# Bias loads on another queue, weight scales matrix by matrix, and a later out product in an eight-core hybrid block

**Profile.** The page is one execution under the profiler, slowest core; times in us unless marked ns, Lnnn a source line. Parts: engine busy times, 40 slices in busy tenths (PEclk is TensorE's granted clock), DMA queues, the critical chain, the costliest instruction groups (busy, mean ns, idle before and its releaser), DMA issues. The chain is left out here.

```text
span 459.8 us, 8760 instructions; the slowest of 8 cores (454.3 to 459.8 us)
## 1 busy us (share of the span) xinstructions
PE 362.7 (79%) x3089; PEld 235.2 (51%) x3089; DVE 366.3 (80%) x715; ACT 277.7 (60%) x602; POOL 199.8 (43%) x282
## 2 busy tenths in 40 slices
PE   0919878796667679999878896795597799999965
PEld 0515554545564346666555554453255566666643
DVE  1396879898868888999988988854898799999861
ACT  2232254534468768888797559747759767775631
POOL 2250434526144666776584335342135334563220
PEclk9967799999756989999998898677989999999996
DMA  7930000000000000000000000000000000000000
GB/s 180 233 80 2 0 3 1 3 2 1 2 0 0 2 1 1 1 2 0 2 1 1 0 2 0 2 0 0 2 0 19 7 23 3 25 23 24 24 24 24
DMA packets 9614, 8.31 MB, mean 18 GB/s; under 512 B 1873, under 2 KB 9314, under 8 KB 9570
## 3 DMA queue, kind: packets, MB, share of 16 engines
q1 hardware_dynamic: 9570, 7.74, 6.4%
HBM read 5.64 MB, written 2.10 MB: 17 GB/s over the span
## 5 line engine op out<-in xcount | busy, mean ns | idle before, releaser
L1204 PE MATMUL banks<-gateT,f_xT 128*128 128x192 f16 (+1 forms) x384 | 75.8, 349 | 30.2 <-ACT f_xT L1305 30.2
L1142 POOL TENSOR_TENSOR f_t<-f_t,f_inverse 128x960 f32<-128x960 f32 (+2 forms) x38 | 60.7, 1597 | 87.0 <-DVE f_inverse L1564 86.8
L1204 PEld LDWEIGHTS banks<-gateT,f_xT 128*128 128x128 f16 x384 | 36.7, 107 | 61.1 <-ACT f_xT L1305 35.8
L1204 PE MATMUL banks<-upT,f_xT 128*128 128x512 f16 (+1 forms) x384 | 67.8, 316 | 0.0
L1534 DVE SCALAR_TENSOR_TENSOR f_total<-f_magic,f_t 128x960 f32<-128x960 f32 (+2 forms) x38 | 39.3, 1034 | 25.5 <-ACT f_magic L1315 25.4
L1204 PEld LDWEIGHTS banks<-upT,f_xT 128*128 128x128 f16 x384 | 33.9, 100 | 17.0
L1507 DVE TENSOR_REDUCE f_scale<-f_t 128x60 f32<-128x960 f32 (+2 forms) x38 | 37.6, 990 | 4.4 <-ACT f_t L1346 1.5
L1549 DVE SCALAR_TENSOR_TENSOR f_on_grid<-f_magic,f_total 128x960 f16<-128x960 f32 (+2 forms) x38 | 37.9, 999 | 0.6
L1305 ACT ACTIVATE f_xT<-banks 128x512 f16<-128x512 f16 x32 | 18.9, 589 | 27.1 <-PE banks L1198 27.1
L1315 ACT ACTIVATE f_magic<-f_t 128x960 f32<-128x960 f32 (+2 forms) x38 | 33.2, 873 | 3.0 <-POOL f_t L1142 2.7
L1499 DVE SCALAR_TENSOR_TENSOR f_t<-banks,units,f_silu 128x704 f32<-128x704 f32 x32 | 28.1, 879 | 8.3 <-ACT f_silu L1334 8.2
(11 more groups left out here) (191 smaller groups left out, 866.5 us busy)
## 6 DMA issues: line engine op xcount, KB each, us to landing
x_res<-L_attn_a_x SPq DMA_DIRECT2D x4, 512.0 KB, 8.8
out<-x_res SPq DMA_DIRECT2D x8, 256.0 KB, 2.1
w_rows<-L_ffn_w_down SPq DMA_DIRECT2D x1, 704.0 KB, 12.1
w_rows<-L_ffn_w_gate SPq DMA_DIRECT2D x1, 640.0 KB, 7.9
w_rows<-L_ffn_w_up SPq DMA_DIRECT2D x1, 640.0 KB, 10.7
w_qkg<-L_attn_a_Wq SPq DMA_DIRECT2D x1, 128.0 KB, 3.8
w_qkg<-L_attn_a_Wk SPq DMA_DIRECT2D x1, 128.0 KB, 3.7
w_qkg<-L_attn_a_Wg SPq DMA_DIRECT2D x1, 128.0 KB, 3.9
```

Of the source, the lines that this page charges most:

```text
L1142: nc.gpsimd.tensor_tensor(t, t, broadcast(inverse[:, blocks].unsqueeze(2), [P, count, QBLOCK]), ALU.mult).then_inc(t_ready, 1)
L1204: last = nc.tensor.matmul(out[:, first:end], xT[:, n % 2, c], w[:, side, wc, first:end], start=j == 0, stop=j == len(passes) - 1)
```

**Old kernel.**

- median of 3 runs: 461.65 us (461.31 to 464.96)
- the profiled execution: 461.64 us, its span 459.8 us
- spans of the 8 cores: 454.3 to 459.8 us, the slowest is core 6
- mean granted TensorE clock of the cores: 0.894 (core 6) to 0.918
- busy of core 6: TensorE 362.7 us (79%), VectorE 366.3 (80%), ScalarE 277.7 (60%), GpSimd 199.8 (43%)

**Reference program.**

```python
def block(x):                                   # x: 16 x 1024 x 256
    x = x + gla(layernorm(x))                   # the part that the change acts on
    x = x + ffn(layernorm(x))
    x = x + selective_ssm(layernorm(x))
    return x + ffn(layernorm(x))                # the same ffn weights again

def gla(x):                                     # per batch row, S = 128
    q, k, v = x @ Wq + bq, x @ Wk + bk, x @ Wv + bv
    g = sigmoid(x @ Wg + bg)
    for t in range(1024):
        state = g[t][:, None] * state + k[t][:, None] * v[t][None, :]
        out[t] = q[t] @ state
    y = x + out @ Wo + bo
    return layernorm(y) * gamma + beta

def quant(x):                                   # blocks of 16, of x and of the ffn's three weights
    scale = max(max(abs(block)) / 6, 1e-12)
    return grid_of_fp4(block / scale) * scale

def ffn(x):                                     # w_gate, w_up: 704 x 256, w_down: 256 x 704
    h = silu(quant(x) @ quant(w_gate).T) * (quant(x) @ quant(w_up).T)
    return quant(h) @ quant(w_down).T
```

**Change tried.** The six bias loads are issued by ScalarE's queue ahead of its table load. The scales of the gate weights alone are computed at the end of step 0; those of the up and down weights, and the peaks of all three, follow in step 1, between the levels. The peaks are turned, the powers of two are found and the lifts are computed in step 2 rather than in steps 0 and 1. The out product of group n and the copy that follows it move from the end of step n+1 to step n+2, behind level 1, and the y product moves from there to a place ahead of level 4. VectorE's addition of y is behind decay 3 (it was behind decay 2).

```diff
--- before.py
+++ after.py
@@ scales_on_vector
-        for j, loads in enumerate((48, 16, 16)):
-            dve.wait_ge(self.loaded[j], loads)
-            nc.vector.tensor_reduce(self.blocks(self.scale, j), ...).then_inc(self.scaled, 1)
-        dve.wait_ge(self.scaled, 3)
        ...
+    def scales_on_vector(self, dve, j):
+        scale, inverse, done = self.blocks(self.scale, j), self.blocks(self.inverse, j), self.SCALE_STEPS * j
        ...
+        dve.wait_ge(self.loaded[j], (48, 16, 16)[j])
+        nc.vector.tensor_reduce(scale, self.rows(j).rearrange("p (b e) -> p b e", e=QBLOCK), AX_X,
+                                ALU.max, apply_absolute_value=True).then_inc(self.scaled, 1)
+        dve.wait_ge(self.scaled, done + 1)
+        nc.vector.tensor_scalar(scale, scale, 1.0 / 6.0, SCALE_FLOOR, ALU.mult, ALU.max).then_inc(self.scaled, 1)
+        dve.wait_ge(self.scaled, done + 2)
+        nc.vector.tensor_scalar(inverse, scale, 1.0 + NUDGE, None, ALU.mult).then_inc(self.scaled, 1)
+        dve.wait_ge(self.scaled, done + 3)
+        nc.vector.reciprocal(inverse, inverse).then_inc(self.inverse_ready, 1)
+
+    def peaks_on_vector(self, dve):
+        dve.wait_ge(self.scaled, self.SCALE_STEPS * 3)
         ...
@@ multiply_on_pool
-        pool.wait_ge(self.inverse_ready, 1)
+        pool.wait_ge(self.inverse_ready, j + 1)
@@ sync
         quantizer.load_gate(sp)
-        for i, b in enumerate((bq, bk, bg)):
-            sp.dma_start(b_qkg[:, i:i + 1], b.rearrange("(p o) -> p o", o=1)).then_inc(biases_in, 16)
-        for dst, b in ((beta_all, beta), (bo_all, bo), (bv_all, bv)):
-            sp.dma_start(dst[:], b.partition_broadcast(P)).then_inc(biases_in, 16)
         quantizer.load_others(sp)
@@ tensor
+        def out_product(n, r):
+            pe.wait_ge(scores_ready, n + 1)
        ...
+            last.then_inc(out_done, 1)
@@ tensor, step
             if b:
                 level(n, r, 0, 0)
                 level(n, r, 0, 1)
+                if k == 2:
+                    pe.wait_ge(state_ready, T)
+                    quantizer.peaks_on_tensor(pe)
                 level(n, r, 1, 0)
                 level(n, r, 1, 1)
-            if k == 1:
+            if k == 2:
                 quantizer.powers_on_tensor(pe)
             if 0 in parts and live(k - 2, groups):
-                y_product(k - 2)
+                out_product(k - 2, p)
             for i in range(2, 8):
+                if i == 4 and 0 in parts and live(k - 2, groups):
+                    y_product(k - 2)
                 ...
-            if k == 0:
-                quantizer.peaks_on_tensor(pe)
             if b:
                 ...
-            if b:
-                pe.wait_ge(scores_ready, n + 1)
                ...
@@ scalar
+        for i, b in enumerate((bq, bk, bg)):
+            act.dma_start(b_qkg[:, i:i + 1], b.rearrange("(p o) -> p o", o=1)).then_inc(biases_in, 16)
+        for dst, b in ((bv_all, bv), (beta_all, beta), (bo_all, bo)):
+            act.dma_start(dst[:], b.partition_broadcast(P)).then_inc(biases_in, 16)
         nc.scalar.preload_act_table_set("sigmoid_and_others")
@@ scalar, step: the copy of the out product, behind the normalisation of group k
-            if 0 in parts and live(k - 2, groups):
-                act.wait_ge(out_done, k - 1)
        ...
+            if not live(k, groups):
+                leave_out()
             if live(k, groups):
                 ...
                 last.then_inc(norm_ready, 1)
+                leave_out()
                 if k in MAGNITUDE_STEP:
@@ vector, step
             decays(0)
+            if k == 2:
+                quantizer.powers_on_vector(dve)
             decays(1)
+            if k == 2:
+                quantizer.lifts_on_vector(dve)
             ...
             decays(2)
+            decays(3)
+            if k == 1:
+                quantizer.scales_on_vector(dve, 1)
             if c:
                 ...
-            decays(3)
+            decays(4)
             if c:
                 ...
-            decays(4)
             if k == 1:
-                quantizer.lifts_on_vector(dve)
+                quantizer.scales_on_vector(dve, 2)
+                quantizer.peaks_on_vector(dve)
             round_part(0)
             ...
             if k == 0:
-                quantizer.scales_on_vector(dve)
+                quantizer.scales_on_vector(dve, 0)
             ...
-            if k == 0:
-                quantizer.powers_on_vector(dve)
```

More of the change, by code:

```diff
@@ L120, in load_others @@
                      self.w_down.rearrange("(m p) k -> p m k", p=P)).then_inc(self.loaded[2], 16)
-    def scales_on_vector(self, dve):
-        nc, half = self.nc, P // 2
-        nc.vector.tensor_copy(self.ident16[:], self.ident[:]).then_inc(self.peaked, 1)
-        for j, loads in enumerate((48, 16, 16)):
-            dve.wait_ge(self.loaded[j], loads)
-            nc.vector.tensor_reduce(self.blocks(self.scale, j), self.rows(j).rearrange("p (b e) -> p b e", e=QBLOCK), AX_X,
-                                    ALU.max, apply_absolute_value=True).then_inc(self.scaled, 1)
-        dve.wait_ge(self.scaled, 3)
[L131 to L135, removed]
+    SCALE_STEPS = 3
+    def scales_on_vector(self, dve, j):
+        nc = self.nc
+        scale, inverse, done = self.blocks(self.scale, j), self.blocks(self.inverse, j), self.SCALE_STEPS * j
+        if j == 0:
+            nc.vector.tensor_copy(self.ident16[:], self.ident[:]).then_inc(self.peaked, 1)
+        dve.wait_ge(self.loaded[j], (48, 16, 16)[j])
[8 more added lines that the diff above has]
+    def peaks_on_vector(self, dve):
+        nc, half = self.nc, P // 2
+        dve.wait_ge(self.scaled, self.SCALE_STEPS * 3)
         per_tile = self.hidden // QBLOCK
@@ L541, in level @@
             last.then_inc(level_done, 1)
+        def out_product(n, r):
+            pe.wait_ge(scores_ready, n + 1)
+            for c in range(T):
+                first = r == 0 and c == 0
+                out = out_ps[:, c * P:(c + 1) * P]
+                last = nc.tensor.matmul(out, v[:, r, c], scoresT[:, c], start=True, stop=first)
+                if not first:
+                    pe.wait_ge(state_ready, T * n + c)
+                    last = nc.tensor.matmul(out, state[:, r * T + c], qk[:, r, 0, c * P:(c + 1) * P],
+                                            start=False, stop=True)
+            last.then_inc(out_done, 1)
         def y_product(n):
@@ L546, in y_product @@
                 pe.wait_ge(output_in, OUTPUT)
+                pe.wait_ge(quantizer.lift_ready, 1)
             pe.wait_ge(outT_ready, n + 1)
@@ L634, in step @@
                 last.then_inc(keys_done, 1)
-            if k == 0:
-                quantizer.peaks_on_tensor(pe)
             if b:
                 pe.wait_ge(keys_ready, n + 1)
-                if n == 0:
-                    pe.wait_ge(quantizer.lift_ready, 1)
                 for c in range(T):
@@ L668, in step, with leave_out @@
         def step(k, p, parts=ALL):
-            if 0 in parts and live(k - 2, groups):
-                act.wait_ge(out_done, k - 1)
-                if k >= 3:
-                    act.wait_ge(y_done, k - 2)
-                nc.scalar.activation(outT, out_ps, ACT.Identity).then_inc(outT_ready, 1)
+            def leave_out():
+                if 0 in parts and live(k - 2, groups):
+                    act.wait_ge(out_done, k - 1)
+                    if k >= 3:
+                        act.wait_ge(y_done, k - 2)
+                    nc.scalar.activation(outT, out_ps, ACT.Identity).then_inc(outT_ready, 1)
+            if not live(k, groups):
+                leave_out()
             if live(k, groups):
```

**Estimate beforehand.** The prediction took attention's levels, where VectorE and TensorE alternate, to bind. Net gains of 4.3 us at the start and 3.4 us at step edges sum to 7.7 us, from 461.65 to 454.0 us, range 449.5 to 459.0.

**Outcome.** Run time went up by 2.7%.

The kernel became slower: 475.01 us, the median of 4 runs (474.43 to 477.04), against 462.75 us (461.31 to 464.96, 4 runs) for the kernel before in the same comparison. The ratio is 1.0269, with a 95% interval of 1.0211 to 1.0326. The profiled execution took 475.47 us; its cores' spans run from 463.2 to 473.7 us, the slowest being core 1. The forecast was 454.0 us.

The account below looks back on a forecast made before the run.

Parts of the forecast that it names:

- VectorE's 1.31, 1.73 and 1.56 us of idle time: Step edges in attention: moving the out product lets each group's first level be there in time, saving 4.6 us.
- The later y product: Step edges: VectorE waits for the y product between levels 3 and 4, lifts and powers enter step 2; costs about 1.2 us.
- Group 0's levels start 6.5 us earlier: Start of attention: gate scales fit in while VectorE waits for loads, so group 0's levels start about 6.5 us earlier.
- less 1 for the bias loads: Start: the bias loads, 0.3 MB, compete with the first x load; 1 us taken off the gain.
- 5.5 us of scales in step 1: Step 1: the other scales go between the levels; gaps take 2.5 of 5.5 us, so 3 us come back as cost.
- the first pair is 1.8 us faster: Group 0: GpSimd's weight multiply and addition finish earlier, so the first pair of decays, 3.58 us, gains 1.8 us.
- Behind 140 us the rest moves as a block: After 140 us nothing is touched; the 319.8 us there should move ahead as a block.
- The strongest counter-case: Y product's wait and early bias loads eat the gains, last stretch's clock 0.02 lower (6 us): 467 us; slower by over 1%: 0.05.

**Why the prediction was wrong.**

The forecast was 454.0 us, 7.7 us less; the kernel took 475.01, 12.3 us more than the 462.75 of the kernel before. **The main cause is the new order of the out and y products.** Put alone into the kernel before it made it 474.33 us against 463.98; taking it out of the changed kernel gave 470.98 against 475.01, and moved the start of the FFN from 151.0 back to 142.9 us, where the kernel before has 139.3. (The intervals of the two ratios to before, 1.0175 and 1.0269, still overlap a little; in the median core, the median of a run's eight core spans, it is 462.0 against 470.5 us.) The loads and the scales cost the rest. The steps of the forecast, one by one:

- *VectorE's 1.31, 1.73 and 1.56 us of idle time ahead of groups 1, 2 and 3 are saved, 4.6 us, since the out product no longer stands ahead of their first scores.* This step failed. The idle time went, and nothing was gained: the first pair of VectorE's gate multiplies of each group reads two SBUF tensors while GpSimd still works through two long operations of its own, and ends 0.3 us after GpSimd is done (0.6 before the change, where it started later), whenever it starts. The pair grew from 1.8 to 3.3 us. With the out product back in TensorE's wait and the y product back behind level 1, so that only the early first level was left of the new order, the step of group 2 took 23.6 to 25.2 us on four cores of the chip, no less than before the change (23.6); with GpSimd's gamma and beta operations cut to 8 of 256 columns the pair took 0.75 to 1.3 us. The forecast had seen this hold at group 0 (3.58 us against 1.79) and explained it rightly, but did not ask what it does at the other edges. An early pair would have spent the idle time waiting for GpSimd: it took 3.45 us instead of 1.78.
- *The later y product, and the part of the weight quantization that moves into step 2, give back 1.2 us.* Mis-sized: the steps of groups 1, 2 and 3 lost 3.2, 3.9 and 4.4 us net (28.9, 27.5 and 34.8 against 25.7, 23.6 and 30.4). With the order alone changed they lost 2.8, 3.8 and 4.3. In the changed kernel's step of group 2 on the slowest core: the pair 1.65 us longer; the out product ahead of level 2 at the lower clock, so that decay 2 came 4.59 us behind the pair instead of 2.64; and 1.8 us of waits of VectorE around the y product ahead of level 4 (1.42 and 0.35). These are 5.4 us, less 1.6 of edge idle, so 3.8 of the 4.0 us that this step took longer there (27.61 against 23.60). The forecast took TensorE's operations at their old durations. But TensorE had kept the upper clock (1.00 in that step) while the out product filled the edge; with waits of 2.08 and 2.04 us there the granted clock was 0.50 from the end of the first wait on, and the out product took 3.8 us instead of 2.1. It could not be mended by moving the out product into the idle time: then the clock fell later, the y product took 3.50 us instead of 1.99 and the kernel 474.52. With the y product also back behind level 1 it took 470.19, so the y product ahead of level 4 is worth about 4.3 us of the loss there (the intervals of the two ratios to before, 1.0123 and 1.0237, just touch).
- *Group 0's levels start 6.5 us earlier, less 1 for the bias loads.* They started 3.3 us earlier in the median, from 23.2 to 29.6 us over the cores, and their first pair ended 2.0 us earlier (32.6 against 34.6). The 1 us was for the first x load (late by about 1 us, as said); what was missed is everything behind it in the other queue: the v weights took 16.1 us to land instead of 5.2 on the slowest cores, and the second x load was up to 9 us late. With the bias loads back on SyncE the levels started at 23.3 us; GpSimd's hold then ate part of it, and the kernel took 474.22.
- *Of the 5.5 us of scales in step 1, gaps take 2.5, and the first pair is 1.8 us faster.* Step 1 (from the levels of group 0 to those of group 1) took 32.3 us against 27.9; with the order undone it took 34.0. The gaps took next to nothing: on the slowest core the moved scales and peaks ran for 6.5 us between the levels, and from the end of group 0's first pair to the start of group 1's it took 27.3 us instead of 22.4 with the new order in both kernels, and 29.2 instead of 24.3 with the old order in both, 4.9 more each time where the forecast had 3. The first pair did not get faster but took 3.0 to 5.2 us, since GpSimd's multiply waits for the gate scales and both came earlier together. This term and the one above together turned a forecast gain of 4.3 us into a loss of 3.6 at the start of the FFN (142.9 against 139.3 with the order undone).
- *Behind 140 us the rest moves as a block.* Nearly right: 297.1 us against 294.8 in the medians. The strongest counter-case named the right signs (the y product's wait, the bias loads, the clock), but 6 us of its 467 us were for a lower clock in that last part, which took only 2.3 us more; the clock that cost time fell in attention.

The Trainium skill (SBUF — State Buffer, Who interferes with whom) says that a VectorE instruction with two SBUF inputs contends with a GpSimd instruction that reads SBUF, and so does one in a 2-port mode, and that whichever issues first keeps the shared ports for its whole instruction. This case agrees: the multiplies with two SBUF inputs ended 0.3 to 0.6 us behind GpSimd's operation, and a 128x96 multiply by a constant took 2.01 us beside GpSimd's addition where the next one took 0.21.

What stays open: the parts add at the start of the FFN (8.8 for the order alone and 3.6 for the rest, against 11.7 for both), and nearly in the median core (10.2 and 3.8, against 12.3), but not in the slowest core that sets the time (10.4 and 7.0, against 12.3, or 11.0 against the same runs of the kernel before as the two parts). No run shows why the slowest core lay 7 us above the median core with the order undone, 3 us above it with the whole change and 4 us in the kernel before. With the order undone the steps of groups 1 and 2 stayed 1.9 and 1.3 us longer than before; part of the weight quantization (the turned peaks, powers and lifts) now stands in the first of them, but no run has it moved alone.

**What to carry to other kernels.**

Before moving work to close an idle gap on one engine, look at what the neighbours do in that gap: here GpSimd was using it, and the engine that arrived early only waited inside its instruction, where the profile counts it as busy. Work that looks like a delay ahead of the next stage may be what keeps TensorE's clock up through a wait; taken out, the clock falls on whatever comes next, and moving that only moves the fall. And before loads go to a second issuing queue, look at what the first one is to bring at that time: here six small early loads held back the large ones that the first stage needed.

**What the runs showed of the hardware.**

- VectorE's two-input multiply of 128x256 fp32 was held by one GpSimd operation at a time: in the slowest core of the changed kernel the first of a pair ended at 91.87 us behind the weight multiply (done at 91.59), the second at 94.36 behind the gamma multiply (94.07). A pair took 0.76 us where GpSimd was done before it, up to 5.2 us otherwise. An operation with one SBUF input was held too: a multiply by a constant of 128x96 took 2.01 us beside GpSimd's addition, and the next one 0.21 without.
- In the slowest core of the changed kernel the granted clock fell from 1.00 to 0.50 at 91.8 us, at the end of a TensorE wait of 2.08 us; 0.4 us of work and a second wait of 2.04 us followed, and the clock was at 1.00 again from 98.6 us on. Before the change one wait of 1.45 us at this place left it at 1.00. With the out product ahead of the waits the fall came later, over the y product.
- With six early loads of 0.33 MB on ScalarE's queue a 128 KB load of SyncE's queue took 8.0 to 16.1 us to land over the eight cores, against 4.9 to 6.5 before and 4.9 to 6.1 with the six loads back on SyncE, while the slowest core's DMA engines were busy for only 0.56 of the first 11.8 us (105 GB/s, against 0.72 and 185 before).
